# Channel aggregates a step later, group statistics in two-column operations, and Pool's side work behind its low part

## The diff under test

`bn_aggr` of A is issued one step later than before, in the step after its last `bn_stats`, and that of B in the step that makes the last `bn_stats` of its image (before, six steps after A's last strip of the image in the interleaved part; now three). In the interleaved part both are now in steps of B. Means and variances of both layers are in two-column tiles: one ScalarE copy and one chain of three Pool operations serve both layers where both are due. Pool does pads, spread and publishing behind the low part and ahead of the scaling of the probabilities; the publishing of the interleaved part is a step earlier. TensorE's products, and the steps in which they are made, are the same.

```diff
-        def mean_copy(act, s, image):
-            at_least(act, gmean_mm, rounds[s, image])
-            nc.scalar.copy(gmean[s][:, :], stat_col[s]).then_inc(gmean_out[s], 1)
...
+        def mean_copy(act, together):
+            at_least(act, gmean_mm, rounds[together[0]])
+            cols = columns_of(together)
+            nc.scalar.copy(gmeans[:, cols], stat_cols[:, cols]).then_inc(gmean_out, 1)
...
         def group_variances(pe, together):
-            for s, image in together:
-                at_least(pe, spread_out[s], image + 1)
...
+            at_least(pe, spread_out, rounds[together[0]])
+            cols = columns_of(together)
+            nc.tensor.matmul(stat_cols[:, cols], group_avg[:, :], spreads[:, cols], start=True, stop=True)\
+                .then_inc(gvar_mm, 1)
...
+            def spread_of(together):
+
+                pool.wait_ge(gmean_out, rounds[together[0]])
+                cols = columns_of(together)
+                done = in_turn(nc.gpsimd.tensor_tensor(devs[:, cols], chans[:, cols, 0], gmeans[:, cols], ALU.subtract))
                 pool.wait_ge(pool_step, done)
+                done = in_turn(nc.gpsimd.tensor_tensor(squares[:, cols], devs[:, cols], devs[:, cols], ALU.mult))
                 pool.wait_ge(pool_step, done)
+                nc.gpsimd.tensor_tensor(spreads[:, cols], squares[:, cols], chans[:, cols, 1], ALU.add)\
+                    .then_inc(spread_out, 1)
...
+            def opens_image(st, settled):
+
+                return st is not None and st.strip % STRIPS == 0 and (ALONE + 4 <= st.n < STEPS - ALONE) == settled
...
             def step(u, before, prev, cur, nxt, after, later):
-                if later is not None and later.strip % STRIPS == 0:
+                if opens_image(later, False):
                     publish(later.stream, later.strip // STRIPS)
-                at_phase(cur, (SPREAD, PAD), statistics)
                 if later is not None and later.n > 1:
                     normalise(nc.gpsimd, pool, later)
                 if after is not None:
                     low_part(after)
+                at_phase(cur, (PAD,), pad_written)
+                together = images_at(cur, SPREAD)
+                if together:
+                    spread_of(together)
+                coming = step_at(u + 4)
+                if opens_image(coming, True):
+                    publish(coming.stream, coming.strip // STRIPS)
                 if cur is not None:
                     normalise_probs(cur, 0)
                     normalise_probs(cur, 1)
...
                 if earlier is not None and earlier.stream == "A":
                     x1_stats(earlier)
+                if prev is not None and prev.stream == "A":
+                    chunk = prev.strip + STAT_LEAD
+                    if chunk < TOTAL and chunk % STRIPS == STRIPS - 1:
+                        channel_stats("A", chunk // STRIPS)
                 if cur is not None and cur.stream == "A" and cur.strip + STAT_LEAD < TOTAL:
                     chunk_stats(cur.strip + STAT_LEAD)
-                for stream in "AB":
-                    at_phase(cur, (CHAN[stream],), lambda phase, s, image: s == stream and channel_stats(s, image))
+                if earlier is not None and earlier.stream == "A" and earlier.strip % STRIPS == STRIPS - 1:
+                    channel_stats("B", earlier.strip // STRIPS)
```

More of the change, by code:

```diff
@@ L123, with at_phase @@
 PE_SLOT_START, PE_SLOT_K, PE_SLOT_V = 114, 129, 160
-CHAN, MEAN, PAD, SPREAD, VAR = {"A": 1, "B": 2}, 3, 3, 4, 4
-def at_phase(step, phases, body, order="AB"):
+MEAN, PAD, SPREAD, VAR = 3, 3, 4, 4
+def at_phase(step, phases, body):
     if step is None or not step.leads:
@@ L134, in at_phase @@
     if g % STRIPS in phases:
-        for s in order:
+        for s in "AB":
             if s == "A" and g < TOTAL - STRIPS:
@@ L172, in window_attention_layers @@
         stat_cols = pt_banks[:, 1, 0:2]
-        stat_col = {s: stat_cols[:, i:i + 1] for i, s in enumerate("AB")}
         ident = sb("ident", [128, 128])
@@ L222, in window_attention_layers @@
         chan = {s: chans[:, i, :] for i, s in enumerate("AB")}
[L223 to L228, removed]
+        gmeans, devs, squares, spreads, gvars = [sb(n, [128, 2]) for n in
+                                                 ("gmeans", "devs", "squares", "spreads", "gvars")]
         grstd = {s: sb(f"grstd_{s}", [128, 1]) for s in "AB"}
@@ L269, in window_attention_layers @@
         gmean_mm = sem("gmean_mm")
-        gmean_out = {s: sem(f"gmean_out_{s}") for s in "AB"}
-        spread_out = {s: sem(f"spread_out_{s}") for s in "AB"}
+        gmean_out = sem("gmean_out")
+        spread_out = sem("spread_out")
         gvar_mm = sem("gvar_mm")
-        gvar_out = {s: sem(f"gvar_out_{s}") for s in "AB"}
+        gvar_out = sem("gvar_out")
         stats_cur = {s: sem(f"stats_cur_{s}") for s in "AB"}
@@ L277, in window_attention_layers, with columns_of @@
         rounds = group_rounds()
+        def columns_of(together):
+            if len(together) == 2:
+                return slice(0, 2)
+            return slice(0, 1) if together[0][0] == "A" else slice(1, 2)
         def group_means(pe, together):
@@ L282, in group_means @@
                 at_least(pe, chan_done[s], image + 1)
-            columns = chans[:, :, 0] if len(together) == 2 else chan[together[0][0]][:, 0:1]
-            sums_to = stat_cols if len(together) == 2 else stat_col[together[0][0]]
-            nc.tensor.matmul(sums_to, group_avg[:, :], columns, start=True, stop=True).then_inc(gmean_mm, 1)
+            cols = columns_of(together)
+            nc.tensor.matmul(stat_cols[:, cols], group_avg[:, :], chans[:, cols, 0], start=True, stop=True)\
+                .then_inc(gmean_mm, 1)
@@ L287, in group_variances @@
         def group_variances(pe, together):
-            for s, image in together:
-                at_least(pe, spread_out[s], image + 1)
-            columns = spreads[:, :] if len(together) == 2 else spread[together[0][0]]
-            sums_to = stat_cols if len(together) == 2 else stat_col[together[0][0]]
-            nc.tensor.matmul(sums_to, group_avg[:, :], columns, start=True, stop=True).then_inc(gvar_mm, 1)
-        def mean_copy(act, s, image):
-            at_least(act, gmean_mm, rounds[s, image])
-            nc.scalar.copy(gmean[s][:, :], stat_col[s]).then_inc(gmean_out[s], 1)
@@ L299, in var_copy @@
-        def var_copy(act, s, image):
-            at_least(act, gvar_mm, rounds[s, image])
-            nc.scalar.activation(gvar[s][:, :], stat_col[s], ACT.Identity, bias=eps[:, :]).then_inc(gvar_out[s], 1)
+            at_least(pe, spread_out, rounds[together[0]])
[6 more added lines that the diff above has]
+            nc.scalar.copy(gmeans[:, cols], stat_cols[:, cols]).then_inc(gmean_out, 1)
@@ L303, in windows_of, with var_copy, images_at @@
+        def var_copy(act, together):
+            at_least(act, gvar_mm, rounds[together[0]])
+            cols = columns_of(together)
+            nc.scalar.activation(gvars[:, cols], stat_cols[:, cols], ACT.Identity, bias=eps[:, :])\
+                .then_inc(gvar_out, 1)
         def windows_of(tokens):
             return tokens[:, :].rearrange("p (w q) -> p w q", q=WPAD)[:, :, 0:N]
-        def stat_copy(act):
-            return lambda phase, s, image: (mean_copy if phase == MEAN else var_copy)(act, s, image)
+        def images_at(step, phase):
+            together = []
+            at_phase(step, (phase,), lambda phase, s, image: together.append((s, image)))
+            return together
@@ L309, in group_averages, with stat_copy @@
+        def stat_copy(act, step):
+            for phase, copy in ((MEAN, mean_copy), (VAR, var_copy)):
+                together = images_at(step, phase)
+                if together:
+                    copy(act, together)
         def group_averages(pe, step, prev):
             for phase, product in ((MEAN, group_means), (VAR, group_variances)):
-                together = []
-                at_phase(step, (phase,), lambda phase, s, image: together.append((s, image)))
+                together = images_at(step, phase)
@@ L317, in group_averages, with stat_copied @@
                     product(pe, together)
-        def stat_copied(pe):
-            return lambda phase, s, image: at_least(pe, (gmean_out if phase == MEAN else gvar_out)[s], image + 1)
+        def stat_copied(pe, step):
+            for phase, copied in ((MEAN, gmean_out), (VAR, gvar_out)):
+                together = images_at(step, phase)
+                if together:
+                    at_least(pe, copied, rounds[together[0]])
         def pair_scores(of, first=0):
@@ L436, in in_turn @@
                 return steps_done[0]
-            def spread_of(s, img):
-                pool.wait_ge(gmean_out[s], img + 1)
-                done = in_turn(nc.gpsimd.tensor_tensor(dev[s][:, :], chan[s][:, 0:1], gmean[s][:, :], ALU.subtract))
+            def spread_of(together):
```

(32 more changed lines are left out.)

## What the kernel has to compute

```python
def _gn(v, G=32, eps=1e-5):          # mean and variance per image and group of 4 channels
    g = v.reshape(B_, H_, W_, G, C_ // G)
    m = jnp.mean(g, axis=(1, 2, 4), keepdims=True)
    s = jnp.var(g, axis=(1, 2, 4), keepdims=True)
    return ((g - m) / jnp.sqrt(s + eps)).reshape(v.shape)
...
# layer 0: windows of 7x7, image rolled by 3, mask of -1e9, 4 heads of 32
attn = softmax(q @ k * DIM ** -0.5 + mask); out = (attn @ v) @ proj_w + proj_b
# layer 1: windows of 7x7, not rolled, relative position bias
attn = softmax(q @ k * hd ** -0.5 + rel_bias); out = (attn @ v) @ proj_w + proj_b
```

## The kernel as it stood

| what | value |
|---|---|
| time, median of 3 | 712.87 us (711.2 to 713.4) |
| profiled execution | 711.8 us, span of the slowest core 710.0 us |
| granted TensorE clock by core | 0.983 to 0.994 |
| PE busy | 688.8 us, 97% |
| VectorE (DVE) busy | 650.1 us, 92% |
| ScalarE (ACT) busy | 644.4 us, 91% |
| Pool busy | 572.9 us, 81% |
| chain that ended last, by engine | PE 77%, DVE 12%, issue 3%, POOL 3%, DMA 2%, ACT 2% |
| Pool, normalising `xn`, L346 | 126 times, mean 1706 to 1708 ns |
| Pool, low part `xn_lo`, L463 | 128 times, mean 946 ns |
| Pool, scaling `probs`, L473 | 256 times, mean 852 ns; 104.7 us idle before them, for DVE |
| Pool, `grstd`, L451 | 16 times, mean 559 to 564 ns |
| Pool, spread and publish copies | 190 ns each |

### Its profile

One profiled execution on the slowest core, in us unless ns is written; L12 is line 12 of the kernel. 1 busy time (PEld: TensorE's weight loads), 2 busy tenths in 40 slices (PEclk: granted clock), 3 DMA queues, 4 the chain that ended last, 5 costly groups with the idle time before them and its releaser, 6 DMA issues.

```text
span 710.0 us, 37903 instructions; the slowest of 8 cores (705.0 to 710.0 us)
## 1 busy us (share of the span) xinstructions
PE 688.8 (97%) x15440; PEld 601.9 (85%) x15440; DVE 650.1 (92%) x1352; ACT 644.4 (91%) x1442; POOL 572.9 (81%) x642
## 2 busy tenths in 40 slices
PE   5799999999999999999999999999999999999996
PEld 4688888888888888888888888888888888888884
DVE  4699999999999999999999999999999999999995
ACT  1599999999999999999999999999999999999994
POOL 2588898888987979888888888888898888889771
PEclk9899999999999999999999999999999999999998
DMA  8310220111111111111011011000000000011111
GB/s 227 108 33 3 51 61 15 39 50 38 44 50 38 38 51 43 38 51 49 28 55 50 27 50 54 27 15 26 27 15 26 27 14 27 26 37 37 43 43 47
DMA packets 22319, 30.67 MB, mean 43 GB/s; under 512 B 4823, under 2 KB 21000, under 8 KB 22152
## 3 DMA queue, kind: packets, MB, share of 16 engines
q1 hardware_dynamic: 21032, 27.85, 12.9%
q10 hardware_dynamic: 1120, 0.40, 0.3%
HBM read 15.36 MB, written 12.85 MB: 40 GB/s over the span
## 4 chain that ended last, share of the span: by engine, by line
PE 77%; DVE 12%; issue 3%; POOL 3%; DMA 2%; ACT 2%; ACTq 1%; SPq 0%
PE low_banks L804 13%; PE low_banks L778 12%; PE low_banks L790 12%; PE o_banks L820 11%; PE q_bank L832 10%; PE q_bank L766 5%; POOL probs L473 3%; PE q_bank L769 3%; DVE sums L702 3%; PE q_bank L767 3%; PE k_bank L767 2%; PE k_bank L766 2%; PE k_bank L769 2%; DVE neg_max L663 2%; DVE logits L671 2%
## 5 line engine op out<-in xcount | busy, mean ns | idle before, releaser
L473 POOL TENSOR_TENSOR probs<-probs,inv_sums 128x392 f32<-128x392 f32 x256 | 212.7, 852 | 104.7 <-DVE inv_sums L710 104.7
L702 DVE TENSOR_REDUCE sums<-probs 128x8 f32<-128x392 f32 x256 | 136.5, 533 | 18.3 <-ACT probs L515 13.9
L671 DVE TENSOR_TENSOR logits<-low_banks,neg_max 128x392 f32<-128x392 f32 x256 | 132.9, 561 | 4.4
L790 PE MATMUL low_banks<-ident,probs 113*113 113x113 f32 x1024 | 129.8, 266 | 4.0 <-POOL probs L473 2.6
L790 PEld LDWEIGHTS low_banks<-ident,probs 113*113 113x113 f32 x1024 | 123.4, 179 | 10.2 <-POOL probs L473 5.9
L515 ACT ACTIVATE probs<-logits 128x392 f32<-128x392 f32 x256 | 124.5, 546 | 3.2 <-DVE logits L671 2.6
L463 POOL TENSOR_TENSOR xn_lo<-xn,xn_hi 128x392 fp32r<-128x392 f32 x128 | 121.1, 946 | 5.7 <-ACT xn_hi L548 5.7
L663 DVE TENSOR_REDUCE neg_max<-low_banks 128x16 f32<-128x784 f32 x128 | 123.2, 962 | 1.5
L523 ACT COPY probs_t<-low_banks 128x392 f32<-128x392 f32 x256 | 112.3, 485 | 5.4 <-PE low_banks L790 4.9
L778 PE MATMUL low_banks<-k_pair,q_t 64*49 64x98 f32 x4096 | 115.3, 250 | 0.7 <-ACT k_pair L528 0.5
L346 POOL TENSOR_SCALAR xn<-x1r,cur_mean_B,cur_rstd_B 128x392 f32<-128x392 f32 x64 | 109.3, 1708 | 1.3 <-issue 1.3
(11 more groups left out here) (95 smaller groups left out, 1213.7 us busy)
## 6 DMA issues: line engine op xcount, KB each, us to landing
out<-y_t SPq DMA_DIRECT2D x64, 196.0 KB, 3.6
xr<-in_x SPq DMA_DIRECT2D x56, 206.5 KB, 3.5
xr<-in_x SPq DMA_DIRECT2D x8, 295.0 KB, 3.8
bias_tab<-in_bias_rev SPq DMA_DIRECT2D x49, 0.8 KB
mask_tab<-in_mask SPq DMA_DIRECT2D x1, 392.0 KB, 8.4
w_qkv_B<-in_qkv_w_B SPq DMA_DIRECT2D x1, 192.0 KB, 6.9
w_qkv_A<-in_qkv_w_A ACTq DMA_DIRECT2D x1, 192.0 KB, 6.1
group_avg<-in_group ACTq DMA_DIRECT2D x1, 64.0 KB, 3.9
```

What stands on the lines that cost most here:

```text
L473: nc.gpsimd.tensor_tensor(heads, heads, inv, ALU.mult).then_inc(probs_done, 1)
L671: nc.vector.tensor_tensor(logits[:, half], pair_scores(half).rearrange("p (j h k) -> p j h k", h=2, k=N), top, ALU.add).then_inc(shifted, 1)
L702: nc.vector.tensor_reduce(sums[:, 2 * half:2 * half + 2, :].rearrange("p h j -> p (h j)"), heads_of(st, half).rearrange("p h j k -> p (h j ...
L790: last = nc.tensor.transpose(pt_banks[0:PAIR_ROWS, half, b * 128:b * 128 + PAIR_ROWS], probs[st.n % 2][0:PAIR_ROWS, 2 * half + h, 2 * pp:2 ...
```

## On the chip

Change in run time: +0.93%.

The kernel after takes 719.0 us against 712.08 us before, each the median of four runs: 1.0093 times as long, 95% interval 1.0079 to 1.0107. So the change costs 6.9 us, where 715.5 us was forecast. The medians are over all executions of a kernel; where some of these fell in a slower state of the chip, that lifts the median by at most 0.5 us, and the ratios leave them out.

A forecast was written before the change was run, and what follows sets the result against it. TensorE was taken to set the pace where the change acts; plus 9.5 us of stall, minus 4.5 for aggregates and minus 2.5 for fewer operations and publishing gave about plus 2.5 us: 715.5 us, range 707 to 720.

The forecast's parts named there:

- The stall: TensorE at the variance product waits about 1.05 us for Pool's later spread, unrecovered, in nine rounds: plus 9.5 us.
- The aggregates: VectorE's channel aggregates move into layer B steps, returning some 0.75 us for about six interleaved images: minus 4.5 us.
- Fewer operations and the publishing: Three spread operations for six, one ScalarE copy for two, publish not holding normalising: 0.3 us, eight images, minus 2.5 us.
- The sum: Whole kernel: plus 9.5, minus 4.5, minus 2.5, about plus 2.5 us, slightly slower, 715.5 us.
- The stronger counter-case: Pool runs further ahead, stall mostly hidden, both gains full: about 707 us; chance of over 0.3% faster 0.30.

## Review

### Why the direction was right, and each term of the sum off

The main cause of the 6.9 us is Pool's new order. The spread of the group statistics was put behind the normalising and the low part, and was ready about 1 us after TensorE's turn for the variance product; TensorE takes its work in order, and sets the pace of the kernel. This cost 11.5 us, and the other parts of the change gave 4.4 us back. With the spread alone put back ahead, the changed kernel took 707.49 us in place of 719.0; with that order alone put into the kernel before, it took 730.27 in place of 711.9. With the spread as late as in the change, and the product put 1.57 us of work further back in TensorE's queue, it took 709.71 us. So it is the wait at that place, and not the lateness of the spread by itself, that costs.

The Trainium skill, page "Trainium Architecture — The Big Picture", section "Inside one NeuronCore", says that each engine has its own instruction stream and that they meet only through semaphores. By it, the order inside Pool's stream is free until another stream asks for a result; this trace agrees, with 8.9 us of waits of TensorE for the spread in nine rounds after, and none before beyond the start.

Point by point:

- The stall. The forecast was that TensorE waits 1.05 us in each of nine rounds, 9.5 us in all, and can't win it back. The wait itself was right: nine waits, 8.9 us, longest 1.1. The term was still too small: taking the order out saves 11.5 us, 1.28 us a round. The product, which before began with its weight load under the end of the V projections, stood on the chain with 0.35 us in place of 0.12 once load and product both had to wait: 0.99 + 0.23 = 1.22 us a round, and nine times that is 11.0 us. The half microsecond that is over was not isolated; a step about 1.5 us longer at TensorE's lower clock, which two of the eight cores had, the slowest among them (last section), may hold it. The Trainium skill, page "TensorE: Matmul & The Clock Gate", section "Step-by-step: what each phase is for", states that TensorE pulls weight loads ahead of matmuls in flight, so that the next weights load while the last matmul runs. The trace agrees for the kernel before: the load began at 243.14 us, and the product ahead of it, the V projections, ended at 243.41. After the change the load came at 247.26 us, only 0.03 us ahead of its own product: both had waited.
- The aggregates. The forecast was minus 4.5 us, 0.75 us in six images. Moved alone, they gave 2.4 us. The mechanism was right: ten steps in a row of 5.187 us where two had been late. The forecast read 0.95 us there, from 203.85 to 230.70 us; but the row at 230.70 is the second half of its transposes, and the first half had begun at 230.06. The two steps were late by 0.44 and 0.33 us, so 0.75 us was a fair price for an image. The size was off because not every image had the full loss to give. In three images the steps gave some 0.8 us; in the first and in the last of the interleaved part about half; and the last image of layer B lost 0.44 us, since in the part where B runs alone its aggregate now follows a `bn_stats` and a full bias table in one step (5.75 us for 5.30, from the first Q product of the step to that of the next).
- Fewer operations and the publishing. The forecast was minus 2.5 us, 0.3 us for each of eight images; without the other parts they gave 1.4 us. The steps got shorter by 0.35 us in four images and by 0.2 to 0.4 in two, and not at all in the rest. The loss of 0.39 us that the forecast read in the two steps with the spread was in part no loss to Pool: 0.12 us of it is the product itself, which stays.
- The sum. The forecast was plus 9.5 less 7, so plus 2.5 (715.5 us); it came to plus 11.5 less 4.4, so plus 7. All three terms erred to the same side. The stronger counter-case, that Pool runs ahead once VectorE is no longer late and hides the stall, did not happen: in that step the two engines stood to each other as before. Pool's scaling of the probabilities ended at 243.86 us, and TensorE's transposes, which need its first half first, had begun at 243.71; before, 241.04 and 240.89, the same 0.15 us.

### What to carry to other kernels

Side work of an idle engine has two deadlines: the engine's own main work behind it, and the turn of whoever reads its result. Before moving it back in its queue, take the time of the reader's turn from the trace and add up what will now stand ahead; here 1.71 + 0.95 + 0.73 us against a turn 2.37 us after Pool had ended the probabilities was enough to see the stall. If the reader's turn can be moved behind its independent work, the deadline moves with it. And count the rounds in which a gain can be had by itself: a loss that comes in every round outweighs a gain that is whole in three of them.

### What the runs showed that had not been expected

- Behind a stall of TensorE its clock was sometimes the lower one. On one core of the changed kernel (core 6, the slowest), the granted clock from 97 to 100 us was 0.64 of full speed, behind a stall of 1.1 us that ended at 95.85, and projections that stand on the chain with 0.18 us elsewhere have 0.33. The window (from:to, its length, busy time and count of PE, PEld, DVE, ACT and POOL, granted clock, DMA share, GB/s):

```profile
97.00:100.00 3.00, 3.00 (x40) 2.85 (x39) 2.16 (x4) 1.80 (x5) 2.75 (x5) 0.64 0.51 102
```

- That step was 6.77 us long in place of 5.18, its length on the other cores. Two of the eight cores had one such step. With stalls of up to 1.8 us (730.27 us, the spread behind the low part with six operations) the clock fell behind 23 of the 48 stalls of both layers, two or three on every core. In the other five kernels, where the product waits in none of its nine rounds, no core's clock fell between 30 us and the last 15 us of the program. The stalls of the other rounds, just as long, were followed by the full clock, and what decides between them is not shown here. The 0.33 and 0.18 us are the levels of 1.2 and 2.4 GHz; the Trainium skill, page "TensorE: Matmul & The Clock Gate", section "Part 1: The HAM clock gate", gives these as the two states of the gate that follows how busy TensorE has been, and the two durations agree with that.
- A Pool operation on two columns took 193 to 198 ns on the mean, on one column 189 to 196 ns: up to two columns the width does not matter and the number of operations does. So the six operations before took 0.68 us more than three.
